# The second product of tiles 8 to 15 as seven half-size products that share PSUM banks, with row sums made in the first product and two deferred blocks in each tile

### What does this kernel compute?

```python
# x is [16, 4096, 1024]; w1 is [4096, 1024], w2 is [1024, 4096]
def _binarize(w):
    alpha = mean(abs(w), axis=1, keepdims=True)
    return alpha * sign(w)

def ffn(xn):
    h = einsum('bsd,hd->bsh', xn, _binarize(w1)) + b1
    h = gelu(h, approximate=False)
    return einsum('bsh,dh->bsd', h, _binarize(w2)) + b2

def attn(xn):
    h_mean = mean(xn, axis=1)                   # of a batch entry, 4096 rows
    G = I + omega + 0.5*omega@omega + omega@omega@omega/6     # omega from h_mean, 64x64
    lie_out = (xn[:, :, :64] @ G) @ omega_out_w.T + omega_out_b
    vq = codebook[argmax(normalize(h_mean @ vq_proj_in_w.T + vq_proj_in_b) @ normalize(codebook).T)]
    out = xn + omega_mix*lie_out + vq_mix*(vq @ vq_proj_out_w.T + vq_proj_out_b)[:, None, :]
    return rmsnorm(out) * norm_w

xn = layernorm(x)
return x + attn(xn) + ffn(xn)
```

### What does the change do?

In tiles 8 to 15 the second product is done by Winograd's form of Strassen's method. For each half `r` of the rows, A is the hidden layer (two blocks of rows by two halves of the inner dimension), B the signs of `w2` (two halves of the inner dimension by two halves of the columns). Seven products of 128 rows, 2,048 inner and 512 columns each stand in place of eight. Their sums of A (`sum1` = A21+A22, `sum2` = sum1-A11, and A11-A21 and A12-sum2 in place in `g0`) are made by VectorE in each tile: those of the first half as the gelu results come, those of the second half during the products. The sums of B (`t1`, `t2`, `t3` in fp8, and a fourth written over B12) are made once, in tiles 5, 7 and 8. Some of the seven products accumulate onto a bank that holds another product, after VectorE has copied or used that; the rest of the additions are VectorE's, with `p1s` and `u2s` as intermediates. The deferred blocks are done two a tile in tiles 8 to 15. Their ring has two slots where it had three, blocks of later tiles come in the order 2, 0, 3, 1, and `dynamic_dma_scratch_size` is set to 4096.

```diff
+def blocks_of(t):
+    return (2, 0, 3, 1) if t > W0 else (0, 1, 2, 3)
+
+
+def deferred_of(t):
+    return [((2 * (t - W0) + i) // 4, (2 * (t - W0) + i) % 4) for i in range(2)] if t >= W0 else []
+
+
 def z_order():
     order = []
     for t in range(NDEF, NTILE):
-        order += [(t, j) for j in range(4)]
-        if 9 <= t < 9 + NDEF:
-            order += [(t - 9, j) for j in range(4)]
+        order += [(t, j) for j in blocks_of(t)]
+        order += deferred_of(t)
     return order
+
+
+Y_AFTER = {2: 3, 0: 4, 3: 7, 1: 8}
+NSTEP = 14
+NSUM = 7
...
-    nc = bass.Bass("TRN2", target_bir_lowering=False)
+    nc = bass.Bass("TRN2", target_bir_lowering=False, dynamic_dma_scratch_size=4096)
...
+            if t >= W0:
+                d0, d1 = deferred_of(t)
+                r2(ZN[d0])
+                store(t, 2)
+                r2(ZN[d1])
+                store(t, 0)
+                store_def(*d0)
+                store_def(*d1)
+                continue
...
+        def product(bank, left, right, first):
+            for k in range(16):
+                mm = t_.matmul(bank[:, :], left(k), right(k), start=(first and k == 0), stop=(k == 15),
+                               skip_group_check=True)
+            mm.then_inc(pe_w, 1)
+
+        def a_of(r, i, jj):
+            return lambda k: g0[:, 512 * (k + 16 * jj) + 256 * i + 128 * r: 512 * (k + 16 * jj) + 256 * i + 128 * r + 128]
+
+        def b_of(jj, i):
+            return lambda k: s2T[:, D * (k + 16 * jj) + 512 * i: D * (k + 16 * jj) + 512 * i + 512]
+
+        def t_of(buf):
+            return lambda k: buf[:, 512 * k: 512 * k + 512]
+
+        def s_of(buf):
+            return lambda k: buf[:, 128 * k: 128 * k + 128]
+
+        def seven(t):
+
+            w = NSTEP * (t - W0)
+            q = NSUM * (t - W0)
+            if t == W0:
+                t_.wait_ge(dve_ev, 8 * W0)
+            else:
+                t_.wait_ge(dve_w, w)
+            t_.wait_ge(act_gelu, 32 * t + 16)
+            product(KB[3], a_of(0, 0, 0), b_of(0, 0), True)
+            lie(*deferred_of(t)[0])
+            t_.wait_ge(act_gelu, 32 * t + 32)
+            if t == W0:
+                t_.wait_ge(dve_tw, 16)
+            product(KB[0], a_of(0, 1, 1), b_of(0, 1), True)
+            t_.wait_ge(dve_w, w + 1)
+            product(KB[3], a_of(0, 0, 1), b_of(1, 0), False)
+            t_.wait_ge(dve_sum, q + 4)
+            product(KB[7], s_of(sum2), t_of(t2), True)
+            product(KB[4], s_of(sum1), t_of(t1), True)
+            t_.wait_ge(dve_w, w + 3)
+            product(KB[7], a_of(0, 1, 0), t_of(t3), False)
+            product(KB[1], a_of(1, 0, 0), b_of(0, 0), True)
+            lie(*deferred_of(t)[1])
+            t_.wait_ge(dve_sum, q + 5)
+            t_.wait_ge(dve_w, w + 5)
+            product(KB[4], a_of(0, 0, 0), b_of(1, 1), False)
+            t_.wait_ge(dve_sum, q + 6)
+            product(KB[2], s_of(sum2), t_of(t2), True)
+            t_.wait_ge(dve_w, w + 7)
+            product(KB[1], a_of(1, 0, 1), b_of(1, 0), False)
+            t_.wait_ge(dve_w, w + 9)
+            product(KB[2], a_of(1, 1, 0), t_of(t3), False)
+            product(KB[3], s_of(sum1), t_of(t1), True)
+            product(KB[7], a_of(1, 1, 1), b_of(0, 1), True)
+            t_.wait_ge(dve_sum, q + 7)
+            t_.wait_ge(dve_w, w + 12)
+            product(KB[3], a_of(1, 0, 0), b_of(1, 1), False)
...
+        b2v = s2T[:].rearrange("p (k d) -> p k d", d=D)
+        t1v = t1[:].rearrange("p (k d) -> p k d", d=512)
+        t2v = t2[:].rearrange("p (k d) -> p k d", d=512)
+        t3v = t3[:].rearrange("p (k d) -> p k d", d=512)
+        gv = g0[:].rearrange("p (k q) -> p k q", q=512)
+        sum1v = sum1[:].rearrange("p (k q) -> p k q", q=128)
+        sum2v = sum2[:].rearrange("p (k q) -> p k q", q=128)
+
+        def sign_sum(which, c):
+
+            lo, hi = slice(4 * c, 4 * c + 4), slice(16 + 4 * c, 20 + 4 * c)
+            if which == 1:
+                ins = v.tensor_tensor(t1v[:, lo, :], b2v[:, lo, 512:1024], b2v[:, lo, 0:512], ALU.subtract, saturate=False)
+            elif which == 3:
+                ins = v.tensor_tensor(t3v[:, lo, :], b2v[:, hi, 512:1024], b2v[:, lo, 512:1024], ALU.subtract, saturate=False)
+            elif which == 2:
+                ins = v.tensor_tensor(t2v[:, lo, :], t3v[:, lo, :], b2v[:, lo, 0:512], ALU.add, saturate=False)
+            else:
+                ins = v.tensor_tensor(b2v[:, lo, 512:1024], b2v[:, hi, 0:512], t2v[:, lo, :], ALU.subtract, saturate=False)
+            ins.then_inc(dve_tw, 1)
+
+        def row_sums(r, lo, hi):
+            a = slice(lo, hi)
+            b = slice(16 + lo, 16 + hi)
+            one = slice(128 * r, 128 * r + 128)
+            two = slice(256 + 128 * r, 384 + 128 * r)
+            v.tensor_tensor(sum1v[:, a, :], gv[:, a, two], gv[:, b, two], ALU.add)
+            v.drain()
+            v.tensor_tensor(sum2v[:, a, :], sum1v[:, a, :], gv[:, a, one], ALU.subtract)
+            v.tensor_tensor(gv[:, a, two], gv[:, a, one], gv[:, a, two], ALU.subtract).then_inc(dve_sum, 1)
+
+        def last_sum(r):
+            one = slice(128 * r, 128 * r + 128)
+            v.drain()
+            v.tensor_tensor(gv[:, 0:16, one], gv[:, 16:32, one], sum2v[:, :, :], ALU.subtract).then_inc(dve_sum, 1)
+
+        def scaled_out(t, j, hf, n):
+
+            s = slice(512 * hf, 512 * hf + 512)
+            c = tmp[:, 512 * (n % 2): 512 * (n % 2 + 1)]
+            zz = zbuf[:, D * j + 512 * hf: D * j + 512 * hf + 512]
+            v.drain()
+            v.tensor_tensor(c, c, alpha2[:, s], ALU.mult)
+            v.drain()
+            v.tensor_tensor(zz, zz, c, ALU.add).then_inc(dve_y, 1)
+
+        def seven(t):
+            w = NSTEP * (t - W0)
+            tm = [tmp[:, 0:512], tmp[:, 512:1024]]
+            d0, d1 = deferred_of(t)
+
+            v.wait_ge(pe_w, w + 1)
+            v.tensor_copy(p1s[:, :], KB[3][:, :]).then_inc(dve_w, 1)
+            last_sum(0)
+            pre(ZN[d0])
+            v.wait_ge(pe_w, w + 3)
+            v.scalar_tensor_tensor(tm[0], KB[3][:, :], 1.0, alpha2[:, 0:512], ALU.mult, ALU.mult).then_inc(dve_w, 1)
+            v.drain()
+            v.tensor_tensor(zbuf[:, 0:512], zbuf[:, 0:512], tm[0], ALU.add).then_inc(dve_y, 1)
+            v.wait_ge(pe_w, w + 4)
+            v.tensor_tensor(u2s[:, :], p1s[:, :], KB[7][:, :], ALU.add).then_inc(dve_w, 1)
+            v.wait_ge(pe_w, w + 5)
+            v.drain()
+            row_sums(1, 0, 16)
+            v.wait_ge(pe_w, w + 6)
+            v.tensor_tensor(p1s[:, :], p1s[:, :], KB[7][:, :], ALU.add).then_inc(dve_w, 1)
+            v.drain()
+            v.tensor_tensor(tm[1], p1s[:, :], KB[4][:, :], ALU.add).then_inc(dve_w, 1)
+            scaled_out(t, 2, 1, 1)
+            v.tensor_tensor(tm[0], p1s[:, :], KB[0][:, :], ALU.add).then_inc(dve_w, 1)
+            scaled_out(t, 2, 0, 0)
+            v.wait_ge(pe_w, w + 7)
+            v.drain()
+            v.tensor_copy(p1s[:, :], KB[1][:, :]).then_inc(dve_w, 1)
+            pre(ZN[d1])
+            v.wait_ge(pe_w, w + 8)
+            v.tensor_tensor(tm[1], u2s[:, :], KB[4][:, :], ALU.add).then_inc(dve_w, 1)
+            scaled_out(t, 0, 1, 1)
+            last_sum(1)
+            v.wait_ge(pe_w, w + 9)
+            v.tensor_tensor(u2s[:, :], p1s[:, :], KB[2][:, :], ALU.add).then_inc(dve_w, 1)
+            fin(*d0)
+            v.wait_ge(pe_w, w + 10)
+            v.scalar_tensor_tensor(tm[0], KB[1][:, :], 1.0, alpha2[:, 0:512], ALU.mult, ALU.mult).then_inc(dve_w, 1)
+            v.drain()
+            v.tensor_tensor(zbuf[:, D: D + 512], zbuf[:, D: D + 512], tm[0], ALU.add).then_inc(dve_y, 1)
+            fin(*d1)
+            v.wait_ge(pe_w, w + 11)
+            v.tensor_tensor(p1s[:, :], p1s[:, :], KB[2][:, :], ALU.add).then_inc(dve_w, 1)
+            v.wait_ge(pe_w, w + 12)
+            v.drain()
+            v.tensor_tensor(tm[1], p1s[:, :], KB[3][:, :], ALU.add).then_inc(dve_w, 1)
+            scaled_out(t, 3, 1, 1)
+            v.wait_ge(pe_w, w + 13)
+            v.tensor_tensor(tm[0], p1s[:, :], KB[7][:, :], ALU.add).then_inc(dve_w, 1)
+            scaled_out(t, 3, 0, 0)
+            v.wait_ge(pe_w, w + 14)
+            v.tensor_tensor(tm[1], u2s[:, :], KB[3][:, :], ALU.add).then_inc(dve_w, 1)
+            scaled_out(t, 1, 1, 1)
...
-                    pre(ZN[(t, j)])
+                    pre(ZN[(t, blocks_of(t)[j])])
+                    if t == W0 and j < 2:
+                        sign_sum(2, 2 + j)
+                    if t == W0 and j >= 1:
+                        v.drain()
+                        for c in ((0, 1), (2,), (3,))[j - 1]:
+                            sign_sum(4, c)
                     if j >= 1:
-                        fin(t, j - 1)
-                fin(t, 3)
+                        fin(t, blocks_of(t)[j - 1])
+                if t >= W0:
+                    for c in range(3):
+                        v.wait_ge(act_gelu, 32 * t + 20 + 4 * c)
```

(140 more changed lines are left out.)

### Where does the old version spend its time?

One profiled execution on the slowest core, in us unless ns is written; L12 is line 12 of the kernel. 1 busy time (PEld: TensorE's weight loads), 2 busy tenths in 40 slices (PEclk: granted clock), 3 DMA queues, 4 the chain that ended last, 5 costly groups with the idle time before them and its releaser, 6 DMA issues.

```text
span 1867.2 us, 24544 instructions; the slowest of 8 cores (1861.9 to 1867.2 us)
## 1 busy us (share of the span) xinstructions
PE 1831.5 (98%) x8432; PEld 898.1 (48%) x8528; DVE 837.8 (45%) x1073; ACT 686.6 (37%) x857; POOL 224.5 (12%) x483
## 2 busy tenths in 40 slices
PE   5999999999999999999999999999999999999998
PEld 3554445454454544445444454544545445454453
DVE  6756455474455455376323134435344443223232
ACT  5785014032250523505225053442524425053240
POOL 2000134101213122000000001101011010000000
PEclk9999999999999999999999999999999999999999
DMA  8656455494415245284311215426153260402101
GB/s 260 209 168 229 132 163 162 130 246 123 154 39 165 102 121 161 46 228 139 107 52 46 101 46 138 111 58 169 23 146 103 57 156 8 130 23 80 57 1 45
DMA packets 114769, 216.34 MB, mean 116 GB/s; under 512 B 65733, under 2 KB 65830, under 8 KB 114650
## 3 DMA queue, kind: packets, MB, share of 16 engines
q1 hardware_dynamic: 102554, 171.55, 32.3%
q0 software_dynamic: 12096, 43.22, 7.9%
HBM read 158.12 MB, written 41.94 MB: 107 GB/s over the span
## 4 chain that ended last, share of the span: by engine, by line
PE 96%; issue 2%; DVE 1%; DVEq 1%; ACT 0%; DMA 0%; POOL 0%; POOLq 0%; ACTq 0%
PE K L592 47%; PE K L608 44%; PE K L707 2%; PE K L623 1%; PE K L624 1%; PE K L719 0%; PE K L696 0%; PE K L573 0%; DMA pring<-x 0%; PE K L675 0%; PE K L674 0%; DVEq L1043 0%; DVEq L753 0%; ACT g L1092 0%; DVE preb L848 0%
## 5 line engine op out<-in xcount | busy, mean ns | idle before, releaser
L608 PE MATMUL K<-s2T,g 128*128 128x512 fp8e4 x3904 | 850.0, 379 | 1.9 <-DVE tmp L823 1.9
L592 PE MATMUL K<-xn_a,s1T 128*128 128x512 bf16 x3750 | 839.0, 380 | 7.2 <-DVE xn_a L794 1.2
L1092 ACT ACTIVATE g<-K,b1c_s,alpha 128x512 bf16<-128x512 f32 x512 | 396.0, 774 | 644.6 <-PE K L592 633.1
L592 PEld LDWEIGHTS K<-xn_a,s1T 128*128 128x128 fp8e4 x3840 | 435.0, 113 | 400.7 <-issue 9.2
L608 PEld LDWEIGHTS K<-s2T,g 128*128 128x128 bf16 x3904 | 381.0, 98 | 463.5 <-issue 6.0
L823 DVE SCALAR_TENSOR_TENSOR tmp<-K,alpha 128x512 f32<-128x512 f32 x96 | 66.3, 690 | 307.7 <-PE K L608 307.6
L837 DVE TENSOR_TENSOR preb<-preb,K 128x512 f32<-128x512 f32 x64 | 43.8, 685 | 301.4 <-PE K L624 301.4
L848 DVE SCALAR_TENSOR_TENSOR preb<-preb,rstd,gamma_rep 128x1024 f32<-128x1024 f32 x64 | 82.0, 1281 | 163.7 <-POOL rstd L470 163.7
L1110 ACT ACTIVATE xnb<-xbr,stt 128x1024 bf16<-128x1024 f32 x56 | 67.9, 1235 | 124.4 <-DMA xbr<-x 70.8
L1143 ACT ACTIVATE preb<-zbuf,stt 128x1024 f32<-128x1024 f32 x48 | 59.3, 1235 | 119.2 <-DMA zbuf<-x 115.7
L477 POOL DMA_DIRECT2D out<-zbuf x55 | 31.2, 568 | 518.2 <-DVE zbuf L831 465.5
(11 more groups left out here) (157 smaller groups left out, 728.7 us busy)
## 6 DMA issues: line engine op xcount, KB each, us to landing
pring<-x SPq DMA_DIRECT2D x75, 512.0 KB, 3.8
xbr<-x SPq DMA_DIRECT2D x56, 512.0 KB, 5.3
out<-zbuf POOLq DMA_DIRECT2D x55, 512.0 KB, 3.2
wreg<-opwz SPq DMA_DIRECT2D x64, 384.0 KB, 5.7
zbuf<-x SPq DMA_DIRECT2D x48, 512.0 KB, 4.5
wreg<-w2t SPq DMA_DIRECT2D x32, 512.0 KB, 4.5
wreg<-w1t SPq DMA_DIRECT2D x16, 512.0 KB, 5.2
out<-pring POOLq DMA_DIRECT2D x16, 512.0 KB, 5.8
```

Of the source, the lines that this page charges most:

```text
L592: mm = t_.matmul(bank[:, :], s1v[:, m, :, c], src[:, 512 * c: 512 * (c + 1)], start=(c == 0), stop=(c == 7))
L608: mm = t_.matmul(bank[:, :], gsrc[:, 512 * k + 128 * j: 512 * k + 128 * (j + 1)], s2T[:, D * k + 512 * hf: D * k + 512 * (hf + 1)], start= ...
L1092: s.activation(g_of(t)[:, 512 * m: 512 * (m + 1)], KB[q % 3][:, :], AF.Gelu, bias=b1c[:, m: m + 1], scale=alpha1[:, m: m + 1]).then_inc(ac ...
```

### What were the times without the change?

| | before |
|---|---|
| time, median of 3 runs | 1868.08 us (1866.71 to 1868.36) |
| profiled execution, span of the slowest core | 1867.2 us |
| spans of the 8 cores | 1861.9 to 1867.2 us |
| TensorE matmul busy | 1831.5 us, 98% |
| VectorE busy | 837.8 us, 45% |
| ScalarE busy | 686.6 us, 37% |
| GpSimd busy | 224.5 us, 12% |
| granted TensorE clock, mean of the slowest core | 0.997 |
| share of the chain that ended last | PE 96%, issue 2%, DVE 1%, DVEq 1% |

### What happened to the run time?

Faster: a run takes 2.6% less time than it did.

The changed kernel takes 1819.49 us (median; 1818.08 to 1822.6) against 1868.22 us (1866.71 to 1869.09) for the kernel before, ratio 0.9738 (95% interval 0.9724 to 0.9752): faster, by 48.7 us. In some executions of these kernels the cores of one die, once of both, were granted a lower clock (0.82 to 0.94) and took 5 to 21% longer; every time here is the median of the other executions.

A forecast was written before the change was run, and what follows sets the result against it. TensorE was taken to bound tiles 8 to 15, the other engines waiting for it. The sum was 1868 - 55 + 3 = 1816 us, or 1838 us with float32 rates; range 1810 to 1838 us.

The forecast's parts named there:

- 32 matmuls fewer: Second products of tiles 8 to 15: 224 matmuls a tile for 256, saving 6.9 us a tile, 55.3 us, all on the path.
- The price of a matmul: Second-product stage: 232 matmuls keep TensorE busy 50.05 of 50.10 us at full clock, so one costs 0.216 us.
- VectorE fits beside TensorE: Tiles 8 to 15: about 43 us of added VectorE work fits beside a stage of about 49 us; order decides.
- the faster rate: Row sums of bf16 at up to twice the float32 rate: no product waits for VectorE; taken as likelier.
- The slower rate: Row sums at float32 rate: eighth, eleventh, fourteenth products wait 1.4, 1, 0.6 us; 3 us a tile, 24 us in all.
- the sums of signs: VectorE sums in tiles 5, 7 and 8: said to fit in idle time, with perhaps 1 to 2 us of slip.
- The end: End of the kernel: one scaling pass more, 0.8 us added.
- The deferred blocks: Deferred attention blocks: said only to move, their matmuls staying the same in number.

### Why was the prediction right, and where a term was off?

**Main cause.** The kernel is 48.7 us faster because TensorE, which is busy 98% of the time at full clock, has 32 matmuls fewer in each of eight tiles. At the 0.216 us that one costs there, this is 55.3 us. With the 32 matmuls of each tile put back and all the new sums kept, the kernel took 1874.1 us, 54.6 us above the changed one. Of the 55.3 us, some 6.4 were lost to a stall in tile 8 and 0.8 to one more pass at the end, as told below.

**The price of a matmul.** The prediction read it from a stretch of the old second product (232 matmuls in 50.1 us) and took it for the new products too. That held: 228 matmuls in 49.2 us in the new stage, with sums as operands and with banks shared between products.

**VectorE fits beside TensorE.** The prediction expected VectorE's work to fit in the stage either way, with TensorE waiting 3 us a tile if the bf16 sums ran at the float32 rate and not at all at a faster one, and took the faster as likelier. It was the faster rate: 1.225 us for 2,048 bf16 elements, where a float32 sum has 1.225 us for 1,024. VectorE is busy 37.1 us of the stage, and TensorE never waits for it in a new second product. The Trainium skill, "VectorE: DVE Perf Modes", section "Side-by-side: where the cycles go for N=2048 bf16", has about 1224 ns for two elements a cycle and about 2293 ns for one. By its section "What auto-detection actually checks", `tensor_tensor` takes the faster mode when every tensor is 16-bit and read and written in steps of one element; the trace agrees, with 1225 ns for bf16 and 2291 ns for fp8.

**The slower rate was priced near the measured sum, but not in its parts.** The prediction had 24 us of waits at the slower rate, and 1838 us in all. With one row sum made three more times ahead of the eighth product of each tile and two others once more, the kernel took 1843.9 us, 24.4 us more than the changed one. But the waits were 1.9 us at the eighth product and at most 0.5 us at the eleventh, none at the fourteenth, where 1.4, 1.0 and 0.6 had been laid out. A tile took 2.7 us more, 22 us in eight, and the rest was TensorE at the lower clock after a wait (1.0 us in each of three tiles of the slowest core). That the sum agrees is in part luck: the three repeats are 3.9 us, 0.7 us more than the float32 rate would have added there, so sums at that rate would have cost less, about 19 us (an estimate: 24.4 less eight times 0.7). The gain holds by 1.7 us of slack at the third product of a tile, 2.0 at the eighth, and 2.4 to 2.5 at the sixth, eleventh and fourteenth.

**The term that was off: the sums of signs.** The prediction said that the sums of signs in tiles 5, 7 and 8 fit in idle time and cost perhaps 1 to 2 us. In tiles 5 and 7 they cost nothing (the second product of tile 5 takes 55.25 us with and without them; from the first product's end in tile 7 to tile 8's start it is 62.8 us against 62.9 in the kernel before). In tile 8 they cost 6.7 us on the slowest core and 5.4 to 5.6 on the others: its first product took 63.7 us there and 62.4 to 62.6 on the others, against 57.0 us with `fin`, the last step of an attention block, put ahead of them. Total idle time of VectorE was the wrong thing to count. Three sums of 2.3 us stood before `fin` in VectorE's order, ScalarE waited 6.0 us for that to write its buffer, and the gelus that feed TensorE are behind this write in ScalarE's order. Of the 6.7 us, 3.8 (the same on every core) are idle time of TensorE and 2.9 are matmuls after it, at half clock for most of 6 us (8 in 3.58 us for 1.73, then two at 0.43 for 0.22, then 12.74 for 12.09). With `fin` first, the kernel took 1813.05 us, 6.4 us less. With 6.4 us there in place of 1 to 2, the prediction's own sum gives 1820 us, where 1819.5 us was measured and 1816 predicted.

**The end.** One scaling pass more stands behind the last product, as predicted: three passes of 0.69 us where there were two.

**The deferred blocks.** The prediction called the deferred attention blocks moved and not removed. With that move alone made in the kernel before (two a tile in tiles 8 to 15 for four a tile in tiles 9 to 12), the ratio was 1.0002 (0.9992 to 1.0012).

### What carries over to other kernels?

On a kernel that TensorE binds at full clock, matmuls taken away come back as time one for one, if each VectorE pass that a bank or an operand waits for ends before TensorE gets there; lay the hand-overs out in time, since a share of busy time says nothing on them. One-off work placed in "idle" time of an engine must stand behind whatever another engine waits for in that queue: here a swap of two groups of lines was worth 6.4 us of 1819. Price an elementwise pass by its type before you place it: five more bf16 sums of 1.2 us in VectorE's queue of each of eight tiles cost 24 us, and an fp8 sum takes 2.3 us for the same elements.

### What did the runs show of the hardware?

- A two-input sum of 2,048 elements a partition took 1.225 us in bf16 and 2.29 us in fp8; 1,024 elements in float32 took 1.225 us.
- A matmul that moved fp8 sums of two to four signs cost what one of plain signs did: 379 ns in the records and 0.216 us from one to the next.
- After 3.8 us of idle time TensorE's granted clock was 0.50 (1.2 GHz) in the next 4 us, on full load, and 1.00 again 6 us after it had resumed; this made a stall of 3.8 us cost 6.7. These are rows of the slowest core; on the other seven the same stall cost 5.4 to 5.6 us. After 1.9 us of idle time it fell in tile 8 of the run with repeated sums and not in its tile 13. The Trainium skill, "TensorE: Matmul & The Clock Gate", section "Part 1: The HAM clock gate (the "warmup" mystery)", says that low is the resting state of this clock and activity lifts it. The rows agree, with 0.50 after the wait and 1.00 before it.
- With all eight cores at dense matmuls, each core's mean granted clock stayed between 0.995 and 0.997 over the profiled run of the changed kernel.
